# Attention scores computed in array tiles of 64 rows by 32 columns instead of 64 by 64

### What is the reference?

```python
h = tok(x)                                    # 1024 tokens x 256
h = h + attn0(layernorm(h))                   # 16 heads of 64, causal, 16 tokens per image
h = h + ffn0(layernorm(h))                    # 256 -> 1024 -> 256, relu, 8-bit floats
h = h + attn1(layernorm(h))                   # as attn0, with an ALiBi slope per head
h = h + ffn1(layernorm(h))                    # int8 product 256 x 256
# attn: logits[h,q,k] = (Q @ K^T) / 8 (+ alibi[h,q,k]), causal mask; softmax; @ V; @ O_w
```

### What was edited?

The scores of 64 by 64 tokens become scores of 32 by 32 tokens, in array tiles of 64 rows by 32 columns. A unit then takes 64 matmuls in place of 32, and only the used blocks are computed. They lie side by side in the slot over all 128 partitions, so that VectorE reads a unit with one instruction over 128 partitions in layer 0, and with two (one per bank) in layer 1, where it had four over 32 partitions. Sizes: P = 128, HT = 4, HP = 64, WIN = 32, GROUPS = 4, UNIT = 16, DH = 64.

```diff
                     for i in range(HT):
-                        for c in range(2):
-                            rows = slice(c * HP, (c + 1) * HP)
-                            cols = slice(i * P + c * HP, i * P + (c + 1) * HP)
-                            at = (j * HT + i) * HP
+                        for g in range(GROUPS):
+                            rows = slice(g * WIN, (g + 1) * WIN)
+                            cols = slice(i * P + g * WIN, i * P + (g + 1) * WIN)
+                            at = (j * HT + i) * WIN
                             for e in range(2):
                                 dims = slice(e * DH, (e + 1) * DH)
-                                mm = pe.matmul(slot[rows, e, at:at + HP], qt[pair % 4][dims, cols],
-                                               kt[pair % 4][dims, cols], start=True, stop=True)
+                                mm = pe.matmul(slot[rows, e, at:at + WIN], qt[pair % 4][dims, cols],
+                                               kt[pair % 4][dims, cols], start=True, stop=True,
+                                               tile_position=(e * DH, g * WIN))
                 mm.then_inc(dve_full, 1)
...
                     dve.wait_ge(dve_full, n + 1)
-                    for g in range(GROUPS):
-                        rows = slice(g * WIN, (g + 1) * WIN)
-                        near = slice(g * WIN % HP, g * WIN % HP + WIN)
-                        src = dslot[n % D_RING][rows, :, :].rearrange("p e (x k) -> p (e x) k", k=HP)[:, :, near]
-                        dst = S[rows, q % 2, :, :]
-                        if layer == 0:
-                            m = keep[rows, :].rearrange("p (x k) -> p x k", x=1).broadcast_to([WIN, UNIT, WIN])
-                        else:
-                            m = alibi[rows, 4 * q:4 * q + 4, :].rearrange("p (h i) k -> p h i k", i=1)\
-                                .broadcast_to([WIN, 4, HT, WIN])
-                            src = src.rearrange("p (h i) k -> p h i k", i=HT)
-                            dst = dst.rearrange("p (h i) k -> p h i k", i=HT)
-                        ins = dve.tensor_tensor(dst, src, m, ALU.mult if layer == 0 else ALU.add)
-                        if g < GROUPS - 1:
-                            step(ins)
-                    ins.then_inc(dve_emptied, 1)
+                    src = dslot[n % D_RING][:, :, 0:2 * HT * WIN]
+                    if layer == 0:
+                        src = src.rearrange("p e (x k) -> p e x k", k=WIN)
+                        dst = s.rearrange("p (e x) k -> p e x k", e=2)
+                        m = keep[:, :].rearrange("p (e x k) -> p e x k", e=1, x=1).broadcast_to([P, 2, 2 * HT, WIN])
+                        dve.tensor_tensor(dst, src, m, ALU.mult).then_inc(dve_emptied, 1)
+                    else:
+                        for e in range(2):
+                            m = alibi[:, 4 * q + 2 * e:4 * q + 2 * e + 2, :].rearrange("p (j i) k -> p j i k", i=1)
+                            ins = dve.tensor_tensor(s[:, e * 2 * HT:(e + 1) * 2 * HT, :]
+                                                    .rearrange("p (j i) k -> p j i k", i=HT),
+                                                    src[:, e, :].rearrange("p (j i k) -> p j i k", j=2, k=WIN),
+                                                    m.broadcast_to([P, 2, HT, WIN]), ALU.add)
+                            step(ins) if e == 0 else ins.then_inc(dve_emptied, 1)
                     dve.wait_ge(dve_emptied, n + 1)
```

### What did one profiled run look like?

How to read it: one execution, slowest core, us unless ns; L and a number is a source line. 1 busy time by engine, 2 the same in 40 slices (tenths; PEclk the granted TensorE clock), 3 DMA queues, 4 the chain that set the end, 5 groups by cost and what they waited for, 6 DMA issues and landing times.

```text
span 318.8 us, 7763 instructions
## 1 busy us (share of the span) xinstructions
PE 285.9 (90%) x3352; PEld 237.8 (75%) x3352; DVE 233.9 (73%) x453; ACT 156.0 (49%) x269; POOL 99.9 (31%) x103
## 2 busy tenths in 40 slices
PE   4996999999999999999999899999999999986412
PEld 3885777887897787789887777788888788775401
DVE  0069999789619978970887998797806679789595
ACT  1058534756543466654668344568362546606200
POOL 3026630116335002623141450033262203203463
PEclk9999799999999999999999999999999999999965
DMA  7999100000000000300740000000000000000003
GB/s 215 349 413 395 36 3 0 4 0 3 2 2 2 0 4 1 135 2 2 249 181 0 0 3 3 0 2 2 2 2 2 0 2 2 2 3 2 0 0 132
DMA packets 8753, 17.19 MB, mean 54 GB/s; under 512 B 1296, under 2 KB 6032, under 8 KB 8208
## 3 DMA queue, kind: packets, MB, share of 16 engines
q1 hardware_dynamic: 8720, 16.71, 14.7%
HBM read 15.66 MB, written 1.05 MB: 52 GB/s over the span
## 4 chain that ended last, share of the span: by engine, by line
PE 75%; DVE 18%; ACT 3%; issue 2%; DMA 1%; POOL 0%; DVEq 0%; SPq 0%
PE banks L466 47%; PE dslot L620 5%; DVE pt L1101 4%; PE dslot L502 4%; PE dslot L549 4%; DVE work L1067 3%; PE banks L520 3%; PE dslot L540 3%; PE dslot L541 3%; PE dslot L608 2%; PE dslot L571 2%; DVE xn L932 2%; DVE work L1091 1%; DVE rowsum L1086 1%; DMA early<-patches_dram 1%
## 5 line engine op out<-in xcount | busy, mean ns | idle before, releaser
L466 PE MATMUL banks<-xt,wqkv 128*128 128x512 f32 x384 | 94.4, 401 | 3.8 <-DVE wqkv L968 3.2
L466 PEld LDWEIGHTS banks<-xt,wqkv 128*128 128x128 f32 x384 | 72.7, 190 | 22.0 <-DVE wqkv L968 3.5
L466 PE MATMUL banks<-wqkv,xt 128*128 128x512 f32 x192 | 51.5, 404 | 0.0
L1101 DVE STREAM_TRANSPOSE pt<-work 32x512 f32<-32x512 f32 x64 | 45.0, 703 | 1.2
L375 POOL TENSOR_TENSOR ot_lo<-ot_full,ot_hi 128x512 fp32r<-128x512 f32 x16 | 21.2, 1348 | 74.4 <-ACT ot_hi L771 74.4
L375 POOL TENSOR_TENSOR ot_lo<-early,ot_hi 128x512 fp32r<-128x512 f32 x16 | 20.3, 1292 | 67.4 <-ACT ot_hi L771 67.4
L466 PEld LDWEIGHTS banks<-wqkv,xt 128*128 128x128 f32 x192 | 34.7, 188 | 8.1
L541 PE MATMUL dslot<-wo_lo,ot_hi 128*128 128x256 f32 x128 | 31.1, 280 | 0.0
L754 ACT ACTIVATE work<-banks 128x512 f32<-128x512 f32 x24 | 14.4, 598 | 28.8 <-PE banks L466 28.8
L1123 DVE TENSOR_TENSOR h<-dslot,h 128x256 f32<-128x256 f32 x16 | 6.0, 416 | 29.8 <-PE dslot L549 29.8
L338 POOL TENSOR_TENSOR rstd<-veps,mhalf 128x4 f32<-128x4 f32 (+1 forms) x9 | 12.3, 1366 | 45.1 <-DVE veps L909 45.1
(11 more groups left out here) (115 smaller groups left out, 503.0 us busy)
## 6 DMA issues: line engine op xcount, KB each, us to landing
work<-wqkv_dram SPq DMA_DIRECT2D x6, 512.0 KB, 9.9
early<-wqkv_dram SPq DMA_DIRECT2D x6, 512.0 KB, 6.2
early<-patches_dram SPq DMA_DIRECT2D x3, 768.0 KB, 9.1
ot<-w_dram SPq DMA_DIRECT2D x2, 1024.0 KB, 15.1
wo<-wo_dram SPq DMA_DIRECT2D x1, 1024.0 KB, 15.0
early<-wo_dram SPq DMA_DIRECT2D x1, 1024.0 KB, 10.2
out_dram<-ot SPq DMA_DIRECT2D x4, 256.0 KB, 2.2
early<-tok_w_dram SPq DMA_DIRECT2D x3, 256.0 KB, 4.3
```

The costliest lines, as they stand in the source:

```text
L466: mm = pe.matmul(out, lhsT(a, k), rhs(b, k), start=((k, a, b) == terms[0]), stop=((k, a, b) == terms[-1]))
L1101: last = dve.transpose(pt[rows, q % 2, :, near], S[rows, q % 2, :, :])
```

### How fast was the old version?

| | |
|---|---|
| Median of three runs | 321.03 us |
| Profiled execution | 320.65 us, span 318.8 us, mean granted clock 0.974 |
| TensorE matmul busy | 285.9 us (90%), 3352 records |
| VectorE busy | 233.9 us (73%), 453 instructions |
| ScalarE busy | 156.0 us (49%) |
| Chain that ended last | PE 75%, DVE 18%, ACT 3%, issue 2% |

### Did it help?

Change in run time: +0.81%.

The changed kernel takes 323.69 us in the median (321.4 to 324.31, five runs) against 320.37 us before, now five runs too. The ratio is 1.0081, 95% interval 1.0042 to 1.012, that is 1.3 to 3.8 us more.

The account below looks back on a forecast made before the run. TensorE was taken to set the time through most of a pass, with VectorE binding at pass ends and in the tail. 321.0 us less 6.0 for the copy plus 2.5 for records gave 317.5 us, range 314 to 328.

Parts of the forecast that it names:

- The new copy: VectorE's score copy: four instructions of 687 ns a unit become one about as long, or two of about 416 ns.
- The copy's gain: TensorE's waits for VectorE at pass ends and the last pass's tail: 5.5 to 6.5 us less, entered as 6.0.
- The spacing of short records: TensorE's scores, 128 records a unit: 9 to 10 ns apart, 0.15 us more a unit, some 2.5 us in all.
- the way to 332 us: TensorE's scores: records no faster than 17 ns apart, 2.2 us a unit, 17 us added, about 332 us.
- streaming is not the limit: TensorE's scores: streaming should take 13.6 ns for 64 columns in four tiles, 3.4 ns for 32 in eight, against 17 measured.
- what counts is how closely short records can follow one another: TensorE's short score records: their spacing sets the cost, and the trace doesn't show it; estimated 9 to 10 ns a record.
- the cost of the records in full beside the gain of the copy: Sum over the kernel: 2.5 us for records, all on the path, added beside 6.0 us saved by the copy.

### Why was the prediction wrong: TensorE's instruction supply was in no term of the sum?

The kernel became 0.8% slower (1.0081, interval 1.0042 to 1.012) where 317.5 us, 1% faster, was forecast. 323.69 us lay inside the range of 314 to 328 us, but on the other side of the kernel before, and not by the way that the range allowed for: that was records following each other no faster than 17 ns, and they came every 9.5 ns.

**The main cause.** TensorE ran out of instructions. A unit of scores went from 64 matmul records to 128, and with their weight loads from 128 to 256 instructions of TensorE. TensorE stood still for 1.47 and 1.19 us in the middle of unit 3 in the first two passes, and unit 2 there took 0.26 and 0.18 us longer than the usual 1.22 us: 3.1 us in all. The second cost is the records themselves: a unit took 1.22 us in place of 1.09 (units 0 and 1 of a pass) or 0.93 us (units 2 and 3, which follow a product), 4 x (2 x 0.13 + 2 x 0.29) = 3.4 us. Together this is more than the 4.9 us that the new copy brought when it was made alone (315.87 against 320.75 us).

The traces of the two kernels add up. Behind the first scores, the new copy took 3.1 us off the first three passes (1.03, 1.03 and 1.02 us where it was made alone) and 1.9 us off the tail (from ScalarE's last step before unit 3's exponential in the last pass to the int8 transposes 22.1 us in place of 24.0), and 0.5 us was lost in the stretch between the layers: 4.5 us less. The spacing of the records cost 3.1 us of the 3.4, as the scores of unit 3 in the last pass stand on neither chain. The stalls and the slightly slower records around them cost 3.3 us. That makes 1.9 us more, against 2.0 us between the two traces. The medians differ by 3.3 us, with an interval of 1.3 to 3.8 us by the ratio; the slower executions of the change were not traced.

**That the stalls are the instruction supply** is shown by four runs. With the old tiles of 64 by 64 and each matmul split in two, the stalls came in the same units, in the first pass after the same 102 records of unit 3. With the new tiles and half the matmuls there were none. With a projection of 1.4 us put between product and scores they vanished, and the kernel took 318.97 us, 0.5% less than before. With 36 matmuls of no use put into an earlier wait, they moved out of unit 3 of the first two passes to just behind unit 2, and others appeared in unit 3 of the last two, at 325.89 us. The DMA view of the changed kernel shows the fetch itself, one packet of 16 KB that starts within 71.0 to 71.2 us, at the first scores of the unit (packets, MB, share of 16 engines):

```profile
q8 instruction: 1, 0.02, 29.6%
```

The timeline of the changed kernel there (start, us, what, xrecords) reads:

```profile
71.11 0.96 PEld L502 LDWEIGHTS dslot<-early 64*32 64x32 f32 x102
71.11 1.07 PE L502 MATMUL dslot<-early 64*32 64x32 f32 x102
...
73.65 0.34 PE L502 MATMUL dslot<-early 64*32 64x32 f32 x26 [1.47 <-issue]
```

102 records, about 200 instructions, went out after the fetch had started, and the next came 2.5 us after its start. The page has 26 instruction packets in all before and 34 after, and 2048 instructions more in 8 packets more are 256 to a packet of 16 KB. Before, product and scores together took 2.0 us for 256 instructions. Now they are 384 in 2.3 us. That alone doesn't stall: in layer 1, product and scores of unit 3 of its first pass take the same 2.3 us without a stop (220.41 to 222.72 us), and there the packet starts at 219.4 us, 1 us ahead of the product, and not at the first scores. So the stall needs the dense stretch and a fetch that starts late in it. The Trainium skill ("Runtime: NRT & Kernel Launch", Instruction fetch mechanics) describes the instruction memory as a FIFO that is refilled in blocks of 16 KiB, 256 instructions; the count of packets agrees. It calls the cost of crossing such a boundary mostly hidden; here single crossings cost up to 1.47 us in the change and 1.97 us with the 36 matmuls of no use, and the measurement decides.

**Point by point.**

- The new copy was forecast as one instruction of about 687 ns or two of about 416. It measured 690 ns and 2 x 418. This step held.
- The copy's gain was put at 5.5 to 6.5 us: about 3 us of waits at the ends of three passes, half a microsecond of smaller ones, and the whole 2.0 us in the last pass. The waits gave 3.1 us and the last pass 1.9 us, as forecast. But 0.5 us was lost between the layers, in the change and with the copy alone, where TensorE waits for four additions on GpSimd that took 3.63 us with the copy alone in place of 3.11; why is open. So the term was 4.5 us in the traces and 4.9 us in the medians of the copy alone, not 6.0.
- The spacing of short records was estimated at 9 to 10 ns, and measured 9.5. The size of the term was off all the same: 0.15 us a unit was taken against 1.09 us, but half the units had taken 0.93 us, so the term was 3.4 us, 3.1 us of it on the path, and not 2.5.
- That short records might follow each other no faster than 17 ns, the way to 332 us, didn't happen with tiles of 32 columns. Something near it did in tiles of 64 by 64: there, with 32 moving columns in place of 64, a record still took 15 to 16 ns, and the kernel 333.92 us. This bears out the forecast's step that streaming is not the limit. The Trainium skill ("TensorEngine Tiling (Array Packing)", Instruction Overhead) warns not to take the tiling factor from a dimension that is already small, and puts a matmul of one column at the latency of one of 60; the nearly equal spacing with 32 and with 64 columns fits that.
- The step that failed most is "what counts is how closely short records can follow one another": it left out where the instructions come from. The 3.1 us of stalls are in no term of the sum, and they turned a gain into a loss.
- The forecast took the cost of the records in full beside the gain of the copy. Taking it so was right. The two halves measured alone would mislead: with the old copy the new tiles cost 4.2 us (324.96 against 320.75 us), because TensorE waited 1.7 us for the copies in place of 3.8, so delays of TensorE fell into waits for VectorE. Added to the copy's 4.9 us this would be a gain of 0.7 us. With the new copy these waits are gone, and the same tiles cost more: 1.0081 / 0.9839 = 1.025, about 7.8 us, by the medians and 6.4 us by the sum of the traces.

### What carries over to other kernels?

When a change cuts matmuls into smaller ones, count TensorE's instructions as well as its columns, and look at how many of them stand back to back. In this kernel 384 instructions in 2.3 us outran the supply where a fetch fell at the start of the scores, and 12 instructions that take 1.4 us, put between the two bursts, were enough to hide it. A gap marked "issue" inside a row of equal matmuls, with an instruction packet about 1 us ahead of it, is the sign. Where two engines wait for each other, the two halves of a change measured alone don't add up to the whole: a delay of one engine hides in a wait that the other half takes away.

### What was not expected of the hardware?

- A fetch of 16 KB of instructions shows as a packet of about 1 us (0.95 us for the one at 71.1 us), but the next matmul came 2.5 us after its start. Where a stall falls depends on all the instructions before it: 144 more, placed in a wait at 28 to 31 us, brought up stalls of 1.44 and 1.97 us at 222 and 280 us.
- In tiles of 64 by 64 a float32 record takes 14.5 to 17 ns with 64 moving columns and 15 to 16 ns with 32; in tiles of 64 by 32 it takes 9.5 ns. Which part of this is the weight load and which the number of tiles wasn't tried.
- Traces differ in whether the clock has a half-speed stretch near 32 us: the trace of the kernel before has one, that of the change has none. The executions of one kernel differ in time along with the mean clock: those of the copy alone took 315.0 and 315.1 us at 0.980 and 0.979, and 316.6 us at 0.969 and 0.968.
